# Attention's tap weights laid out by TensorE and moved loads; transforms by real and imaginary rows

## What was changed

The table of attention's taps comes as 9 rows of values beside 0/1 rows that say where each goes; TensorE multiplies them, ScalarE copies the result out, GpSimd multiplies by the pointwise weights, ScalarE rounds. ScalarE takes over the copies of ones and one of the shifted copies of each slab. Layer 1's raw weights are loaded by SyncE right after x, and its products and combinations stand at other blocks. The transforms keep 64 real numbers of a patch's spectrum as rows (real parts, then imaginary parts): one spectrum of q, two of k, each k spectrum times q's, and two matmuls back that add in PSUM.

```diff
-COS_SIN, COS_MINUS_SIN, COS, SIN = range(4)
+PLAIN, CROSSED = range(2)
+SPECTRA = 3
-        PRODUCT_AT, COMBINE_AT = 11, 14
+        PRODUCTS_AT, COMBINES_AT = (3, 7, 15, 23), (11, 19, 25, 28)
+        TABLE_PIECES = [slice(0, 3), slice(3, 6), slice(6, ATT_PASSES)]
# SyncE, after the loads of x
+            sp.wait_ge(x_in[PAIRS - 1], 16)
+            for load in (small_load(1), taps_load(1, slice(0, SPLIT)), taps_load(1, slice(SPLIT, TAPS))):
+                sp.dma_start(*load).then_inc(raw_loaded[1], 16)
...
-                            move_centre(sp, phase, o)
+                            if o > 1:
+                                move_centre(sp, phase, o)
# GpSimd
-            pool.wait_ge(x_in[PAIRS - 1], 16)
-            pool.wait_ge(raw0_loaded, 16 * len(RAW0_LOADS))
-            raw_load(1, small_load(1))
-            raw_load(1, taps_load(1, slice(0, SPLIT)))
-            pool.wait_ge(t_ready[2], moved(0, 2)[0])
-            raw_load(1, taps_load(1, slice(SPLIT, TAPS)))
-            pool.wait_ge(att_conv, 8)
+            pool.wait_ge(pw0_loaded, 16)
+            for n, at in enumerate(TABLE_PIECES):
+                pool.wait_ge(taps_copied, n + 1)
+                pw = raw0_pw[:, 0 if n < 2 else 1, :].unsqueeze(1).broadcast_to([128, at.stop - at.start, 3 * C])
+                pool.tensor_tensor(raw0_taps[:, at, :], raw0_taps[:, at, :], pw, ALU.mult).then_inc(w_product[0], 1)
+            pool.wait_ge(att_conv, 4)
# TensorE
+            pe.wait_ge(tap_table_loaded, 16)
+            for n, at in enumerate(TABLE_PIECES):
+                for p in range(at.start, at.stop):
+                    mm = pe.matmul(bank[n][:, 3 * C * (p - at.start):3 * C * (p - at.start + 1)], tap_rows[:, p, :], tap_values, start=True, stop=True)
+                mm.then_inc(taps_spread, 1)
...
-                for n, (f, c0) in enumerate([(COS_SIN, 0), (COS_MINUS_SIN, 0), (COS, CQ), (SIN, CQ)]):
+                for n, (f, c0) in enumerate([(PLAIN, 0), (PLAIN, CQ), (CROSSED, CQ)]):
...
-                pe.matmul(inverse_out(i)[:, span(i, CQ)], inverse_dft, flat(zsum[:, :, :])[:, span(i, CQ)], start=True, stop=True).then_inc(inv_done, 1)
+                out = inverse_out(i)[:, span(i, CQ)]
+                pe.matmul(out, inverse_dft[:, 0, :], both_products[:, 0, span(i, CQ)], start=True, stop=False)
+                pe.wait_ge(prod_done, 2 * (i + l * PIECES) + 2)
+                pe.matmul(out, inverse_dft[:, 1, :], both_products[:, 1, span(i, CQ)], start=False, stop=True).then_inc(inv_done, 1)
# ScalarE
+            act.dma_start(tap_table[0:TAPS, :], d["taps0"]).then_inc(tap_table_loaded, 16)
+            act.dma_start(raw0_pw[:, :, :], d["pw0"]).then_inc(pw0_loaded, 16)
...
-                        ins = act.copy(taps[HALF + WHOLE:128, 0, 1, lo:hi, 0:W - 1], xn[0:WHOLE, 0, lo:hi, 1:W])
...
+            for n, at in enumerate(TABLE_PIECES):
+                act.wait_ge(taps_spread, n + 1)
+                act.copy(flat(raw0_taps[:, at, :]), bank[n][:, 0:3 * C * (at.stop - at.start)]).then_inc(taps_copied, 1)
+                act.wait_ge(first_loaded, 16 * len(FIRST_LOADS))
+                act.copy(taps_c[ONES:128, n], ones_row[ONES:128, :].unsqueeze(1).broadcast_to([128 - ONES, STAGED, W]))
+            for n, at in enumerate(TABLE_PIECES):
+                act.wait_ge(w_product[0], n + 1)
+                act.copy(w_att[:, at, 0, :], raw0_taps[:, at, :]).then_inc(w_rounded[0], 1)
             norm(NORM0)
-            act.wait_ge(w_product[0], 2)
-            act.copy(w_att[:, :, 0, :], raw0_taps[:, :, :]).then_inc(w_rounded[0], 1)
             first_copies(0)
             normalise_x(0, 1)
+            act.wait_ge(parts, 1)
+            move_centre(act, 0, 1)
+            def shift_middle(o):
...
+                act.copy(taps[HALF + WHOLE:128, k, 0, :, 0:W - 1], xm[h:h + WHOLE, e, :, 1:W]).then_inc(staged_act, 1)
+            shift_middle(1)
...
+                    if k == 2 and o + 2 < SLABS:
+                        shift_middle(o + 2)
...
-                    run(save_xs, l, o - 1, 0)
-                    run(save_xs, l, o - 1, 1)
+                    run(save_xs, l, o - 1)
# VectorE
-                if e < PAIRS - 1:
-                    dve.wait_ge(first_loaded, 16 * len(FIRST_LOADS))
-                    ones(e)
...
-            dve.wait_ge(raw0_loaded, 16 * len(RAW0_LOADS))
-            dve.tensor_tensor(raw0_taps[:, 0:6, :], raw0_taps[:, 0:6, :], raw0_pw[:, 0, :].unsqueeze(1).broadcast_to([128, 6, 3 * C]), ALU.mult).then_inc(w_product[0], 1)
-            dve.tensor_tensor(raw0_taps[:, 6, :], raw0_taps[:, 6, :], raw0_pw[:, 1, :], ALU.mult).then_inc(w_product[0], 1)
+            dve.wait_ge(w_rounded[0], len(TABLE_PIECES))
+            dve.tensor_tensor(w_att[:, :, 1, :], raw0_taps[:, :, :], w_att[:, :, 0, :].bitcast(F32), ALU.subtract).then_inc(w_built[0], 1)
             scales(NORM0)
             dve.wait_ge(gn_ready, NORM0 + 1)
-            normalise_first(0)
-            dve.wait_ge(w_rounded[0], 1)
-            dve.tensor_tensor(w_att[:, :, 1, :], raw0_taps[:, :, :], w_att[:, :, 0, :].bitcast(F32), ALU.subtract).then_inc(w_built[0], 1)
...
-                    dve.tensor_copy(taps[HALF + WHOLE:128, k, 0, :, 0:W - 1], xm[h:h + WHOLE, e, :, 1:W])
+                if phase == 0 and o == 1:
+                    stage_pair(0, 1)
...
+            normalise_first(0)
             stage_first(0)
-            stage_pair(0, 1)
             stage(0, 1)
...
-                at = xs[:, j, span(i, CQ)]
-                dve.tensor_tensor(spectrum_out(i, 3) if j else at, at, spectrum_out(i, 2 + j), ALU.mult).then_inc(prod_done, 1)
-            def add_products(l, i):
...
-                dve.scalar_tensor_tensor(out=flat(zsum[:, :, :])[:, span(i, CQ)], in0=xs[:, 0, span(i, CQ)], scalar=1.0, in1=spectrum_out(i, 3), op0=ALU.mult, op1=ALU.add).then_inc(sum_ready, 1)
+                dve.tensor_tensor(both_products[:, j, span(i, CQ)], xs[:, span(i, CQ)], spectrum_out(i, 1 + j), ALU.mult).then_inc(prod_done, 1)
```

More of the change, by code:

```diff
@@ L103, in build @@
         qk_lo = put("qk_lo", BLOCKS, 2 * CQ, dtype=F32R)
[L104 to L107, removed]
+        dft = put("dft", 2, 2, 128, dtype=F32R)
+        eye_and_inverse = put("eye_and_inverse", 3, 128)
+        eye, inverse_dft = eye_and_inverse[:, 0, :], eye_and_inverse[:, 1:3, :]
+        xs, both_products, z = put("xs", BLOCKS * CQ), put("both_products", 2, BLOCKS * CQ), put("z", 2, BLOCKS, CQ)
         yt_hi, yt_lo = put("yt_hi", SLAB, dtype=F32R), put("yt_lo", SLAB, dtype=F32R)
@@ L132, in build @@
         raw0_pw, raw0_taps = place("raw0_pw", 2, 3 * C), place("raw0_taps", ATT_PASSES, 3 * C)
+        tap_table = place("tap_table", 3 * C + ATT_PASSES * 128)
+        tap_values, tap_rows = tap_table[0:TAPS, 0:3 * C], tap_table[0:TAPS, 3 * C:].rearrange("p (a b) -> p a b", b=128)
         v_pix = place("v_pix", PAIRS, BLOCKS, 2 * C)
@@ L142, in build @@
         raw_at = place.end()
-        raw_dft = place("raw_dft", 2, 4, 128)
+        raw_dft = place("raw_dft", 2, 2, 128)
         raws = [None] + [place(f"raw{l}", PASSES + 3, 3 * CQ) for l in (1, 2)]
@@ L163, in sem @@
             return ctx.enter_context(nc.semaphore(name))
-        first_loaded, raw0_loaded, att_loaded, loaded = sem("first_loaded"), sem("raw0_loaded"), sem("att_loaded"), sem("loaded")
+        tap_table_loaded, pw0_loaded, taps_spread, taps_copied, staged_act = sem("tap_table_loaded"), sem("pw0_loaded"), sem("taps_spread"), sem("taps_copied"), sem("staged_act")
+        first_loaded, att_loaded, loaded = sem("first_loaded"), sem("att_loaded"), sem("loaded")
         raw_loaded = [None, sem("raw1_loaded"), sem("raw2_loaded")]
@@ L231, in spectrum_out @@
                 return ps_f[n][:, 0:BLOCKS * CQ]
-            return ps_f[2 * (i - FIRST_HALF) + n // 2][:, 256 * (n % 2):256 * (n % 2) + BLOCKS // 2 * CQ]
+            at = 256 * (n // 2)
+            return ps_f[2 * (i - FIRST_HALF) + min(n, 1)][:, at:at + BLOCKS // 2 * CQ]
         def inverse_out(i):
@@ L662, in _ @@
                     pe.wait_ge(staged, o + 1)
+                    pe.wait_ge(staged_act, o)
                 for k in range(BLOCKS):
@@ L755, in spectrum @@
                 wait(pe, prod_done, 2 * (earlier(i) + l * PIECES + 1))
-                wait(pe, sum_ready, earlier(i) + l * PIECES + 1)
                 if l == 0 and i == 0:
@@ L765, in inverse @@
             def inverse(l, i):
-                pe.wait_ge(sum_ready, i + l * PIECES + 1)
+                pe.wait_ge(prod_done, 2 * (i + l * PIECES) + 1)
                 if i < FIRST_HALF:
@@ L920, in first_copies @@
                         wait(act, pool_cleared, 1 - part)
-                        act.copy(taps[HALF:HALF + WHOLE, 0, 1, lo:hi], xn[0:WHOLE, 0, lo:hi])
-                        ins = act.copy(taps[HALF + WHOLE:128, 0, 1, lo:hi, 0:W - 1], xn[0:WHOLE, 0, lo:hi, 1:W])
+                        ins = act.copy(taps[HALF:HALF + WHOLE, 0, 1, lo:hi], xn[0:WHOLE, 0, lo:hi])
                     else:
```

(75 more changed lines are left out.)

20 lines of the change are left out of this document (6 added, 14 removed).

## What the kernel has to compute

```python
# layer 0: qkv = 3x3 depthwise conv of a 1x1 conv, attention over channels, projection
qkv = conv1x1(gn(x), w_qkv); qkv = depthwise3x3(qkv, w_dw)
# layers 1 and 2:
hidden = conv1x1(gn(x), w_hidden) + b_hidden
q, k, v = split(depthwise3x3(hidden, w_dw) + b_dw, 3)          # 96 channels each
out = irfft2(rfft2(q in 8x8 patches) * rfft2(k in 8x8 patches))
out = layernorm_over_channels(out) * gamma + beta
x = x + conv1x1(v * out, w_out) + b_out
# layer 3: directional recurrent scans over rows and columns (untouched)
```

## Baseline

| stretch of the slowest core | span, us | TensorE busy | VectorE busy | ScalarE busy | granted clock | DMA share |
|---|---|---|---|---|---|---|
| start, 8 to 16 | 8 | 1.14 | 6.79 | 3.98 | 1.00 | 0.43 |
| first slab, 16 to 20 | 4 | 3.69 | 3.81 | 2.58 | 1.00 | 0.93 |
| attention, 30 to 50 | 20 | 15.93 | 12.45 | 7.13 | 0.91 | 0.71 |
| attention, 50 to 70 | 20 | 18.02 | 12.12 | 9.19 | 1.00 | 0.40 |
| layer 1, 130 to 140 | 10 | 10.00 | 5.88 | 5.82 | 1.00 | 0.24 |
| end of layer 1, 160 to 170 | 10 | 7.89 | 7.98 | 5.44 | 0.87 | 0.01 |
| layer 2, 220 to 230 | 10 | 10.00 | 6.05 | 5.91 | 1.00 | 0.24 |

### Its profile

One profiled execution on the slowest core, in us unless ns is written; L12 is line 12 of the kernel. 1 busy time (PEld: TensorE's weight loads), 2 busy tenths in 40 slices (PEclk: granted clock), 3 DMA queues, 4 the chain that ended last, 5 costly groups with the idle time before them and its releaser, 6 DMA issues. The chain is left out here.

```text
span 431.2 us, 14009 instructions; the slowest of 8 cores (427.9 to 431.2 us)
## 1 busy us (share of the span) xinstructions
PE 371.9 (86%) x5082; PEld 330.9 (77%) x5082; DVE 282.7 (66%) x1294; ACT 196.1 (45%) x618; POOL 194.1 (45%) x410
## 2 busy tenths in 40 slices
PE   0588798489999997499999997599999959999996
PEld 0578694389898995389999995389888848889884
DVE  6855952697775658734575658667777736777774
ACT  1534442767755564336765555464137760111110
POOL 4121100054776674052755556145555525555773
PEclk9998998889999997579999998569999987999997
DMA  6567640152222000052222000000000000000011
GB/s 175 170 166 191 160 138 0 26 143 56 68 57 54 17 1 2 0 146 50 64 61 55 16 2 2 0 5 5 4 5 4 5 3 5 4 4 4 27 28 30
DMA packets 16341, 21.01 MB, mean 49 GB/s; under 512 B 9584, under 2 KB 10624, under 8 KB 16240
## 3 DMA queue, kind: packets, MB, share of 16 engines
q1 hardware_dynamic: 13824, 12.38, 11.9%
q0 software_dynamic: 2016, 6.96, 5.6%
q10 hardware_dynamic: 432, 0.78, 0.8%
HBM read 7.72 MB, written 0.79 MB: 20 GB/s over the span
## 5 line engine op out<-in xcount | busy, mean ns | idle before, releaser
L826 PE MATMUL bank<-fronts,w_part 112*128 112x32 bf16 x2298 | 111.7, 182 | 8.6 <-DVE fronts L1507 4.7
L596 POOL TENSOR_TENSOR below<-fronts 112x64 f32<-112x64 f32 x260 | 75.6, 291 | 76.4 <-DVE fronts L1488 56.3
L826 PEld LDWEIGHTS bank<-fronts,w_part 112*128 112x128 bf16 x2298 | 88.2, 98 | 24.2 <-issue 3.3
L849 PE MATMUL bank<-fronts,w_part 112*128 112x64 bf16 (+1 forms) x1155 | 81.7, 199 | 0.0
L1488 DVE TENSOR_TENSOR fronts<-bank,below 112x32 f32<-112x32 f32 x514 | 73.3, 182 | 6.9 <-PE bank L826 3.3
L739 PE MATMUL bank<-w_conv,taps 128*128 128x288 f32 x504 | 77.1, 299 | 0.1
L739 PEld LDWEIGHTS bank<-w_conv,taps 128*128 128x128 f32 x504 | 70.3, 188 | 1.1 <-issue 0.3
L849 PEld LDWEIGHTS bank<-fronts,w_part 112*128 112x128 bf16 x1155 | 53.8, 99 | 0.0
L522 POOL TENSOR_TENSOR qk_lo<-qk_now,qk_hi 128x384 fp32r<-128x384 f32 x30 | 32.0, 1072 | 46.8 <-ACT v_ring L1009 39.7
L866 PE MATMUL bank<-fronts,one_part 112*128 112x128 bf16 (+3 forms) x195 | 43.8, 232 | 0.8 <-ACTq L1103 0.5
L1007 ACT CAST qk_hi<-bank 128x192 fp32r<-128x192 f32 x64 | 21.5, 336 | 45.6 <-PE bank L746 40.4
(11 more groups left out here) (188 smaller groups left out, 659.9 us busy)
## 6 DMA issues: line engine op xcount, KB each, us to landing
taps<-xm SPq DMA_DIRECT2D x19, 160.0 KB, 2.5
taps<-xh SPq DMA_DIRECT2D x31, 80.0 KB, 2.2
raw<-in_raw_small POOLq DMA_DIRECT2D x2, 720.0 KB, 5.9
raw<-in_taps POOLq DMA_DIRECT2D x2, 720.0 KB, 5.8
taps<-xm SPq DMA_DIRECT2D x21, 63.0 KB, 3.0
taps_c<-taps SPq DMA_DIRECT2D x30, 40.0 KB, 2.0
raw<-in_taps POOLq DMA_DIRECT2D x2, 576.0 KB, 5.3
taps_c<-taps SPq DMA_DIRECT2D x30, 36.0 KB, 2.0
```

What stands on the lines that cost most here:

```text
L596: pool.tensor_tensor(below[0:SPAN, s % BELOWS, at:, :], fronts[0:SPAN, s, at:2, 1:1 + U], upper(s, at, 2 - at)[:, :, 1:1 + U], ALU.subtrac ...
L826: mm = pe.matmul(out, w_part[part][0:SPAN, 3 * way + du, :], front[:, :, du:du + U], start=first and du == 0, stop=last and du == 2, skip_ ...
L849: pe.matmul(rest_out(m, part, len(piece)), w_part[order][0:SPAN, 3 * rest_way(run_, m, part) + du, :], front[:, :, du:du + U], start=order ...
```

## Timing with the edit

The edit saved 1.3% of the run time.

The changed kernel takes 428.12 us at the median of five runs (427.44 to 439.51). Against the kernel before on the same chip the ratio is 0.987, with a 95% interval of 0.9854 to 0.9887: 1.3% faster. The medians themselves are not compared, since some runs of both kernels were disturbed; the ratio leaves those out.

A forecast was written before the change was run, and what follows sets the result against it. TensorE's matmuls were taken to bound the middle layers, and waits for others the start and attention. Slabs +1.5, layer ends -1.4, start -1.8 and attention -4 sum to -5.7, so 428.3 us; range 421 to 435, 8 chances in 10.

The forecast's parts named there:

- within 2%: Whole kernel: the outcome that its time stays within 2% of the kernel before, given a chance of 0.70.
- the start: Before the first convolution: it should begin near 14.5 us instead of 16.31, through lighter VectorE work, saving 1.8 us.
- the ends of the layers: Each layer's end: VectorE loses the sum of products, ScalarE one copy; about 0.7 us a layer, 1.4 in all.
- attention's term: Attention: earlier raw loads, SyncE's first move on ScalarE and spread weight pieces shorten stalls, saving 4 us of some 6.
- some 6 us of stalls: Attention: the estimated time lost to TensorE's waits and slower matmuls, of which the forecast took 4 us as gain.
- two stalls of 1.33 us: Later in attention: two stalls of 1.33 us should shrink once the weight pieces are spread out.
- VectorE's copies of ones: Start: without three copies of 0.49 us, VectorE is ahead of the group statistics, worth about 1 us.
- the split of the weights: Start: it leaves the stretch between normalising and staging, saving about 0.7 us more.
- Slabs of the layers: Middle layers: three split matmuls go, a second full-precision product comes; +0.11 us a slab, +1.5 us over fourteen whole slabs.
- which the prediction had feared: Start: a short TensorE burst long before its first real work could leave the clock lower through the first slabs.

## Looking back

### Why the prediction was wrong in its terms, though its total came out

The prediction was 428.3 us, from 434.0: a ratio of 0.987, which is the measured one, with "within 2%" as the likeliest case. The total is luck: attention gave 3.5 us more than forecast, the start 2.3 us less and the ends of the layers at least 1.4 us less. The step that failed is the size of attention's term, and with it the sign of the start's.

- **The main cause is the order of the loads in attention, 1.0% of the time.** With layer 1's raw weights and the small constants loaded at their old places, and its weight pieces at their old blocks, the changed kernel ran at 1.0004 of the kernel before; with the loads early and only the pieces back, at 0.9903. The move of slab 3 landed 6.3 us after its issue before, behind 576 KB of raw weights, and 3.3 us after it now; with the loads put back it took 7.8 us. The mechanism was named in the prediction: large loads delay a slab's small move, VectorE waits for that move in the middle of its folds, TensorE runs out of folded banks and, on some cores, then works at a lower clock. On the slowest core the granted clock from 34 to 38 us was 0.57 before and is 1.00 in the changed kernel.
- **The size of that term was wrong: -4 us forecast for attention, about -7.5 us measured** (first block of slab 1 to the first matmul behind the convolutions, on the median core, 42.4 to 34.8 us). The forecast counted some 6 us of stalls, which is 2.30 and twice 1.33 us of waits and the 0.8 us that seven matmuls took longer behind the first, and took 4 of them. The runs showed that next to all of it goes: TensorE's waits from the first block of slab 1 to the last convolution went from between 4.6 and 5.9 us a core to none on six cores and 1.0 and 1.2 us on two. The mean granted clock of that stretch went from 0.96 on the median core to 1.00, worth 1.7 us of 40.8 by my estimate.
- **The spread of the weight pieces is the second cause, 0.3 to 0.4% of the time** (ratio 0.9903 with them put back, 0.9864 to 0.987 without). Inside attention's convolutions it weighs nearly as much as the loads: 33.2 us in the changed kernel, 36.4 with the pieces back, 40.4 with the loads back too (median cores, one profile each). The prediction had it as two stalls of 1.33 us that shrink; with the pieces back, three waits of 0.46, 0.93 and 0.94 us stand there on every core.
- **Behind attention the clock gave some cores 1.7 us that the prediction did not have.** From the last convolution to the norm of layer 1 a core takes 13.07 us at full clock or 14.77 us at a mean of 0.88. Before, two cores of eight had the short one, in the changed kernel six, with the loads put back one.
- **What is left of the change adds up to about nothing.** The kernel with the late loads and the old pieces still has ScalarE's share of the shifts, its first move, TensorE's tap table and the new transforms, and it ran at 1.0004. What each of these is worth was not tried alone, but for the transforms.
- **The raw weights alone were not enough.** Moved alone in the kernel before, they gave 0.5%: the stall passed to the next slab, behind the small constants and the transforms' 512 KB table. The changed kernel issues the constants four blocks earlier and has a table of 256 KB that lands in 3.6 instead of 7.5 us. The smaller table is not needed for it: with the old transforms and their 512 KB table put back into the changed kernel, TensorE had no wait from 30 to 45 us on any core. Nor are the spread pieces, as the kernel with these put back had no wait there longer than 1.0 us. That leaves the early constants (or the new start), which were not tried alone.
- **The start was wrong in sign: -1.8 us forecast, +0.5 measured** (first convolution at 16.23 and then 16.76 us on the median core). It had two steps. The first, that VectorE's copies of ones delay the statistics by about 1 us, held: without them the last statistics begin 0.02 us after x has landed, instead of 0.87. But x itself landed later, at 8.69 instead of 8.14 us. On the median core it landed at 8.1 to 8.6 us in the three kernels that have the old start and at 8.7 to 9.4 us in the five that have the new one; the new loads of ScalarE beside it may be why, which was not tried. The second step, that the split of the weights leaves the path and saves 0.7 us, failed. The split now stands ahead of the norm's scales, behind ScalarE's rounding, and from the last statistics to the norm's reciprocal it takes 4.8 instead of 3.8 us. Between that and staging only 0.2 us are won, since two copies that VectorE took over stand there (0.35 and 0.28 us). With the split moved back behind the normalisation, the changed kernel's time stayed the same (ratio 0.9864), as the 1.21 us are on VectorE's path in either place.
- **Slabs of the layers: right.** +0.11 us a slab was forecast from three split matmuls (0.54 us) against one full product (0.65); the period of a slab grew from 9.93 to 10.03 us on the slowest cores, and from 9.78 to 9.88 on the median ones.
- **Ends of the layers: wrong, -1.4 us forecast, none seen.** The prediction took the sum of products and one copy, 0.7 us a layer, to lie on the path. In the rows below, first of before and then of the changed kernel, the last half slab's spectra begin at 164.53 and 159.30, and the statistics on its way back at 169.27 and 164.12: 4.74 and 4.82 us later. On the median core it is 4.33 and then 4.84 us in layer 1, and 4.24 and 4.32 us in layer 2. The sum of products is gone and the first product back starts 0.4 us sooner (3.46 instead of 3.85 us after the spectra), but two full products at the lower clock take 0.5 us more (1.36 instead of 0.89 us up to the statistics). The new transforms put into the kernel before alone gave a ratio of 1.0002 (0.9986 to 1.0017), which is also what +1.5 and -1.4 us would give, so the time alone does not tell the two apart; the stretches do, as the end of layer 1 took 4.92 us in that kernel. Taken out of the changed kernel, the transforms gave 0.9837 against 0.987: a cost between 0 and 1.4 us, which the runs do not settle further.

```profile
164.53 0.36 PE L762 MATMUL bank<-qk_hi,dft 128*128 128x192 f32 x1 [0.34 <-DVE qk_lo L1320]
...
168.38 0.85 PE L771 MATMUL bank<-zsum,eye_and_inverse 128*128 128x192 f32 x2
...
169.27 0.44 DVE L1338 BATCH_NORM_STATS2 bank<-bank 128x6 f32<-128x96 f32 x2 [0.49 <-PE bank L771]
```

```profile
159.30 0.35 PE L776 MATMUL bank<-qk_hi,dft 128*128 128x192 f32 x1
...
162.76 0.68 PE L786 MATMUL bank<-both_products,eye_and_inverse 128*128 128x192 f32 x2
163.23 0.85 PE L788 MATMUL bank<-both_products,eye_and_inverse 128*128 128x192 f32 x2
...
164.12 0.44 DVE L1363 BATCH_NORM_STATS2 bank<-bank 128x6 f32<-128x96 f32 x2 [0.95 <-PE bank L788]
```

The Trainium skill, in "DMA: Bandwidth & Descriptors", section "Issuing engines are not separate DMA queues", says that DMAs started by the scalar, sync or gpsimd engine run on the same 16 DMA engines and interleave. The trace agrees: in the kernel before, an 80 KB move from SyncE took 6.3 us when it went out 0.7 us after GpSimd's 576 KB, and with only the raw weights moved away from it the same move took 2.2 us on every core.

### What to carry to other kernels

Bulk loads that nobody needs yet can be what stalls a kernel, when small transfers on the critical path travel beside them: put them where the queues are idle and the computation waits for something else, and then look at the next load in line, for the stall may only move to it. A wait that stands in an engine's stream of regular work costs its own length and, on some cores, a slower clock after it. An operation "taken off" an engine gains only if that engine was what the next step waited for; read what ends the wait once it is gone.

### What the runs showed of the hardware

- The same stall cost some cores the clock and others not. In the kernel before, the granted clock from 34 to 38 us was between 0.57 and 0.68 on four cores, after waits of TensorE of 1.70, 1.94, 2.30 and 2.81 us, and 1.00 on the other four, after waits of 1.51, 1.74, 2.18 and 2.27 us. In the kernel with the raw weights alone moved it was 0.72 from 38 to 44 us after a wait of 2.66 us. After a wait of 1.01 us in the changed kernel seven matmuls took 1.17 us, full speed. The levels are 1.2 and 2.4 GHz, so such a mean is a mix of the two.
- An 80 KB move lands in 2.2 us with no bulk load beside it, in 5.6 to 6.6 us when it goes out 0.7 us behind 576 KB, and in 5.6 to 7.9 us behind 720 KB (eight cores each).
- A matmul of 384 columns on split operands takes 0.18 us in a row of its kind and a full-precision one 0.65 us, 3.7 times as long, so that three split ones are cheaper than one full one (0.53 against 0.65 us). The Trainium skill, "FP8 and Floating Point Precision", section "TensorE Precision Notes", says that true FP32 takes four passes through the array; 3.7 is near that.
- TensorE's work on the tap table, 3.72 us from 3.17 us on and then idle but for the norm's four small matmuls, left no mark on the clock, which the prediction had feared: it was 1.00 from 8 to 20 us, as before the change.
